# One-block Householder steps: the dot ahead of the pivot's sign on VectorE

## The chip, the cores and the metric

The kernel runs on one core of one Trainium2 chip. The metric is the device time of one execution in microseconds (us), as the median of several runs; a profile of one further execution gives the trace. Engines are named as in the profile: PE (TensorE, matrix products), DVE (VectorE), ACT (ScalarE), POOL (GpSimd), SP (SyncE, which issues the DMAs). Every engine works through its own list of instructions in order; semaphores order them against each other, and also against the same engine's earlier instructions, since an instruction may start before the one ahead has written its result.

## The reference

The input is x (32 x 256 x 128) and a normalised adjacency matrix adj (256 x 256). Two graph layers follow one another, each behind a layer norm and a relu and each added to x. The first needs the eigenvectors of a Laplacian:

```
deg = sum(A, 0) + sum(A, 1) - diag(A)
L_norm = d_inv_sqrt[:, None] * (diag(deg) - A) * d_inv_sqrt[None, :]
_, U = eigh(L_norm)                       # 256 x 256
h = relu(einsum('mn,bnd->bmd', U.T, features) @ W1 + b1)
out = einsum('nm,bmd->bnd', U, h @ W2 + b2)
...                                       # second layer: two graph convolutions, then small LSTMs over windows of 1 to 4 nodes
```

The change lies in the first part of eigh, which brings the symmetric matrix into tridiagonal form.

## The kernel before, in words

The matrix A (256 x 256, float32) lies in SBUF as two blocks of 128 rows. K = 255 Householder steps make it tridiagonal, each step k a chain through four engines. The vector x of a step is what is left of a row; its norm and the sign of its pivot give the reflection, and A is updated on both sides. Steps k = 0 to 126 work on both blocks of rows ("two-block"); from k = 127 on (b0 = 1) only the second block is left ("one-block"), and the slice that is worked on is 127 wide at first and one element narrower in each step. The change touches one-block steps alone.

One step, by the line numbers of the profile:

- L1104 (VectorE) writes x of the step. L700 (TensorE) lays it out as a row in PSUM (xb) and increments xrow_ready; L706 (TensorE) sums its squares, and L490 (ScalarE) takes the root.
- Meanwhile VectorE finishes the update of A that belongs to the step before: L1111 (wk), L1117, L1121 (zc) and L1127, which increments upd1.
- VectorE then takes half, minus or plus 0.5 by the sign of the pivot x0 (L1055), and the dot y = A x (L1060), which the profile shows as two records: the product junk and the read of its accumulator into y. The read increments y1_ready; POOL (ym, L323) and TensorE (L715) go on from y.
- L1078 (VectorE) multiplies root and half, which gives the new off-diagonal element pb. L1082, L1084 (pc), L1087 (reciprocals), L1096 (cx) and L1098 (gqn) follow, with work on POOL beside them, and L1104 writes the next x.

In a two-block step the same lines run, with L1067, L1070 and L1074 in place of L1078 and L1082, and the dot once for each block.

An instruction's waits are written out by hand ahead of it (dve.wait_ge); the order of the instructions on an engine is the order of the program.

Of the kernel before, what the change touches and what calls it, by code (L numbers as in the profile page):

```python
# [19 lines left out]
ALU = mybir.AluOpType  # L20
# [14 lines left out]
def gnn_kernel(nc, x, adj, W1, b1, W2, b2, Wg0, bg0, Wg1, bg1, Wih, Whh, bih, bhh, out):  # L35
# [33 lines left out]
    with ExitStack() as ctx:  # L69
# [923 lines left out]
        def _(dve):  # L993
# [14 lines left out]
            tt, ts, stt = v.tensor_tensor, v.tensor_scalar, v.scalar_tensor_tensor  # L1008
# [36 lines left out]
            for k in range(K):  # L1045
                c0 = k + 1
                b0 = 0 if k < P - 1 else 1
# [3 lines left out]
                x0, s_, y0_ = xb[:, c0:c0 + 1], sb_[:, 0:1], sb_[:, 1:2]  # L1051
                zs, sigma = bank[0][:, 0:2], bank[0][:, 1:2]
                pb, prn, nc_ = NG[:, k, 0:1], RC[:, k, 0:1], RC[:, k, 1:2]
                dve.wait_ge(S["xrow_ready"], k + 1)
                ts(half[:, 0:1], x0, 0.0, 0.5, ALU.is_lt, ALU.subtract).then_inc(S["half_ready"], 1)  # L1055
                for b in reversed(bl):
                    e = P if b == 0 else N
                    if k:
# [3 lines left out]
                if k == SUM_AT[3] + 1:  # L1062
                    dve.wait_ge(S["ln_root"], 1)
                    v.reciprocal(rstd[:], rstd[:]).then_inc(S["ln_rstd"], 1)
                dve.wait_ge(S["half_ready"], k + 1)
                if b0 == 0:
                    tt(half[:, 1:2], half[:, 0:1], x0, ALU.mult).then_inc(S["hx_ready"], 1)  # L1067
# [107 lines left out]
            for s in range(SWEEPS):  # L1175
# [84 lines left out]
                x0, x1, y0, y1 = down[:, 0, 0:w], down[:, 1, 0:w], bank[7][:, 0:w], bank[7][:, w:2 * w]  # L1260
# [283 lines left out]
```

## Time and profile before

| what | us |
|---|---|
| median of 3 runs | 1554.34 (1554.03 to 1554.41) |
| span of the profiled execution | 1552.5 |
| VectorE busy in it | 1231.8 (79%) |
| TensorE matmul busy in it | 1246.1 (80%) |

The span runs from the first to the last instruction of the program in one profiled execution. Of that execution only the span is recorded; the runs that are timed include what lies ahead of the first and behind the last instruction. A busy share is an average over stages: the Householder steps from about 19 to 761 us, the eigenvalue sweeps behind them, then the two layers. What a change in one stage is worth is read from that stage.

### The profile page before, as it was taken

The numbers are of one execution on the slowest core, as the hardware profiler recorded it, in microseconds if no ns is written. First come the engines' busy times: TensorE is split into PE (matmuls) and PEld (weight loads), VectorE is DVE, ScalarE is ACT, GpSimd is POOL, SyncE is SP. The second block draws the span as 40 slices with busy tenths as digits, with TensorE's granted clock in tenths as the row PEclk, the third lists the DMA queues.
The fourth block names the chain that finished last, engine by engine and source line by source line (L and its number), as shares of the span: only waits on it lengthen the run. The fifth ranks groups of instructions, "written<-read, shape, count | busy, mean of one in ns | idle before, by whom it ended". The sixth has DMA issues, their size and how long they took to land.

```text
span 1552.5 us, 25400 instructions
## 1 busy us (share of the span) xinstructions
PE 1246.1 (80%) x5862; PEld 1006.8 (65%) x5862; DVE 1231.8 (79%) x6134; ACT 680.9 (44%) x2428; POOL 356.8 (23%) x1884
## 2 busy tenths in 40 slices
PE   5888888999986667777455665466999999999998
PEld 4666677777764555555334343264778789999997
DVE  7999999988888888888899999996772355555555
ACT  2333333344443444322132543341334587968676
POOL 5233333333345555555300000002000011010100
PEclk9999999999999999999988787787999999999999
DMA  6000000000000000000000000000000000000001
GB/s 177 1 1 1 1 1 1 1 1 1 2 1 1 1 1 1 1 1 1 1 1 0 1 1 0 1 1 1 1 1 1 1 1 1 1 1 28 1 29 55
DMA packets 23404, 12.65 MB, mean 8 GB/s; under 512 B 5075, under 2 KB 22230, under 8 KB 23254
## 3 DMA queue, kind: packets, MB, share of 16 engines
q1 hardware_dynamic: 23254, 11.03, 2.6%
q8 instruction: 48, 0.79, 0.2%
q14 instruction: 102, 0.84, 0.2%
HBM read 6.83 MB, written 4.19 MB: 7 GB/s over the span
## 4 chain that ended last, share of the span: by engine, by line
DVE 56%; PE 32%; issue 9%; ACT 2%; DVEq 1%; DMA 0%; POOL 0%; POOLq 0%
PE bank L888 8%; DVE A L1127 5%; PE bank L890 5%; PE bank L897 4%; DVE RC L1210 4%; DVE O L1218 4%; DVE junk L1060 3%; DVE zc L1121 3%; DVE pa L1206 3%; DVE wk L1111 3%; DVE O L1214 3%; DVE pc L1084 3%; PE pair L888 3%; DVE gqn L1098 2%; DVE A L1117 2%
## 5 line engine op out<-in xcount | busy, mean ns | idle before, releaser
L494 ACT ACTIVATE ncp<-pc,RC 128x2 f32<-128x2 f32 (+1 forms) x254 | 75.0, 295 | 305.6 <-DVE RC L1087 305.6
L715 PE MATMUL bank<-O,y 128*128 128x2 f32 x510 | 142.4, 349 | 65.2 <-DVE y L1060 59.6
L700 PE MATMUL bank<-ident,O 128*128 128x128 f32 x382 | 148.2, 457 | 51.4 <-DVE O L1104 38.2
L645 ACT ACTIVATE H<-bank,gate_b 128x128 f32<-128x128 f32 (+2 forms) x468 | 166.9, 466 | 50.9 <-PE bank L890 37.9
L715 PEld LDWEIGHTS bank<-O,y 128*128 128x128 f32 x510 | 127.8, 311 | 77.6 <-issue 72.0
L700 PEld LDWEIGHTS bank<-ident,O 128*128 128x128 f32 x382 | 60.1, 198 | 139.6 <-DVE O L1104 139.6
L723 PE MATMUL pair<-ident,pc 128*128 128x128 f32 x381 | 145.4, 451 | 4.5 <-DVE pc L1084 1.1
L888 PE MATMUL bank<-O,WlT 128*128 128x128 f32 (+1 forms) x672 | 144.9, 327 | 4.6 <-DVE O L1486 2.8
L323 POOL TENSOR_TENSOR ym<-y,below 128x2 f32<-128x2 f32 (+1 forms) x254 | 49.1, 193 | 351.2 <-DVE y L1070 250.3
L1117 DVE SCALAR_TENSOR_TENSOR A<-pair,cx,A 128x254 f32<-128x254 f32 (+63 forms) x380 | 121.6, 320 | 0.4 <-issue 0.2
L888 PEld LDWEIGHTS bank<-O,WlT 128*128 128x128 f32 x672 | 110.8, 191 | 16.4 <-ACT H L645 8.3
L1127 DVE SCALAR_TENSOR_TENSOR A<-bank,zc,A 128x254 f32<-128x254 f32 (+63 forms) x380 | 111.9, 322 | 4.5
L1511 DVE TENSOR_TENSOR H<-H 128x128 f32<-128x128 f32 (+2 forms) x96 | 33.4, 348 | 91.7 <-ACT H L645 91.6
L438 POOL COPY Wl<-O 128x344 f32<-128x344 f32 (+1 forms) x24 | 16.9, 751 | 373.0 <-DVE O L1491 373.0
L490 ACT ACTIVATE root<-bank 128x1 f32<-128x1 f32 x255 | 43.6, 171 | 134.2 <-PE bank L706 87.8
L890 PE MATMUL bank<-H,WlT 128*128 128x128 f32 (+1 forms) x480 | 98.4, 286 | 0.0
L541 ACT ACTIVATE sgn<-O 128x1024 bf16<-128x1024 f32 (+1 forms) x24 | 32.2, 1341 | 145.5 <-DVE O L1218 145.5
L711 PE MATMUL pair<-O,A 128*128 128x1 f32 x254 | 74.5, 362 | 24.5 <-DVE A L1127 21.0
L775 PE MATMUL pair<-sgn,identb 128*128 128x512 bf16 x28 | 15.3, 548 | 94.1 <-ACT sgn L541 76.4
L1060 DVE CUSTOM_DVE_ANT_0 junk<-A,bank 128x255 f32<-128x255 f32 (+63 forms) x382 | 90.2, 261 | 0.0
L711 PEld LDWEIGHTS pair<-O,A 128*128 128x128 f32 x254 | 63.7, 312 | 35.2 <-DVE A L1127 32.4
L1104 DVE SCALAR_TENSOR_TENSOR O<-cx,gqn,tm 128x2 f32<-128x2 f32 (+1 forms) x254 | 56.3, 222 | 27.0 <-POOL tm L336 0.8
(458 smaller groups left out, 3465.9 us busy)
## 6 DMA issues: line engine op xcount, KB each, us to landing
X<-in_x SPq DMA_DIRECT2D x2, 2048.0 KB, 11.4
out<-X SPq DMA_DIRECT2D x32, 128.0 KB, 1.9
adj_sb<-in_adj SPq DMA_DIRECT2D x1, 256.0 KB, 2.9
W1s<-in_L_gnn_W SPq DMA_DIRECT2D x1, 64.0 KB, 8.9
W2s<-in_L_gnn_W SPq DMA_DIRECT2D x1, 64.0 KB, 3.1
Wg0s<-in_L_gnn_Wg SPq DMA_DIRECT2D x1, 64.0 KB, 2.8
Wg1s<-in_L_gnn_Wg SPq DMA_DIRECT2D x1, 64.0 KB, 2.8
Wl<-in_L_gnn_Wih SPq DMA_DIRECT2D x1, 0.5 KB, 6.5
```

The lines of the kernel that those rows point to most:

```text
L494: a(ncp[:, bs], pc[:, bs], ACT.Identity, scale=RC[:, k, 1:2]).then_inc(S["ncp_ready"], 1)
L645: ins = a(gates[:, q, i, 0:n], gate_at(p, q, i), fn, bias=gate_b[:, p - 1, i:i + 1])
L700: ins = nc.tensor.transpose(xb[:, b * P:(b + 1) * P], R[:, b, k, 0:1].to_broadcast([P, P]), idf)
L711: mm(y01, A[:, 1, 0:P], R[:, 1, k, 0:1], start=True, stop=True).then_inc(S["y01_ready"], 1)
L715: ins = mm(sb_[:, 0:2], y[:, 1:2].to_broadcast([P, P]), R[:, 1, k, :], start=True, stop=(k >= P - 1))
L723: nc.tensor.transpose(prow[:, b * P:(b + 1) * P], pc[:, b:b + 1].to_broadcast([P, P]), idf).then_inc(S["prow1_ready" if b else "prow0_read ...
L888: last = mm(gate_at(p, q, i), WlT[:, 0, p - 1, i, :], window(c, p, t, part), start=True, stop=(t == 0))
L890: last = mm(gate_at(p, q, i), WlT[:, 1, p - 1, i, :], hst_at(p, q, n), start=False, stop=True)
L897: last = mm(bank[dst][:, a_ * N:(a_ + 1) * N], H[:, b, 2 * c + a_, :], M[:, b, :], start=(b == 0), stop=(b == 1))
L1060: v.tensor_tensor_reduce(out=junk2[:, b, c0:e], in0=A[:, b, c0:e], in1=xb[:, c0:e], scale=1.0, scalar=0.0, op0=ALU.mult, op1=ALU.add, accu ...
L1117: stt(out=A[:, b, c0 + 1:e], in0=prow[:, c0 + 1:e], scalar=cx[:, b:b + 1], in1=A[:, b, c0 + 1:e], op0=ALU.mult, op1=ALU.add).then_inc(S["a ...
L1127: stt(out=A[:, b, c0 + 1:e], in0=xb[:, c0 + 1:e], scalar=zc[:, b:b + 1], in1=A[:, b, c0 + 1:e], op0=ALU.mult, op1=ALU.add).then_inc(S["upd ...
```

## The change

In one-block steps the instruction that takes half moves from ahead of the dot to behind it. Its wait for xrow_ready is an instruction of the program of its own, and it stays where it was, so that it now stands directly ahead of the dot's wait for upd1. In two-block steps the order stays as it was. No instruction is added, removed or resized; the same values are computed.

```
                 dve.wait_ge(S["xrow_ready"], k + 1)
-                ts(half[:, 0:1], x0, 0.0, 0.5, ALU.is_lt, ALU.subtract).then_inc(S["half_ready"], 1)
+                if b0 == 0:
+                    ts(half[:, 0:1], x0, 0.0, 0.5, ALU.is_lt, ALU.subtract).then_inc(S["half_ready"], 1)
                 for b in reversed(bl):
                     e = P if b == 0 else N
                     if k:
...
                 if k == SUM_AT[3] + 1:
                     dve.wait_ge(S["ln_root"], 1)
                     v.reciprocal(rstd[:], rstd[:]).then_inc(S["ln_rstd"], 1)
+                if b0:
+                    ts(half[:, 0:1], x0, 0.0, 0.5, ALU.is_lt, ALU.subtract).then_inc(S["half_ready"], 1)
                 dve.wait_ge(S["half_ready"], k + 1)
```

## Rows read from the trace of the kernel before

**Rows 1.** The profile page: the span, and the chain by engine.

```profile
span 1552.5 us, 25400 instructions
...
DVE 56%; PE 32%; issue 9%; ACT 2%; DVEq 1%; DMA 0%; POOL 0%; POOLq 0%
```

**Rows 2.** Busy us and instructions of each engine, clock, DMA; one-block stretch.

```profile
core 0: us, PE busy (x) PEld busy (x) DVE busy (x) ACT busy (x) POOL busy (x), PEclk, DMA share, GB/s
...
451.00:761.00 310.00, 213.54 (x762) 162.97 (x762) 266.83 (x1781) 105.81 (x464) 171.66 (x1016) 1.00 0.00 1
```

**Rows 3.** Instructions on tile half: count, duration ns min/median/max, first and last start.

```profile
L1078 DVE TENSOR_TENSOR NG<-root,half x128: 95/159/191, 451.1 to 761.0; 128x1 f32<-128x1 f32 x128
```

**Rows 4.** Timeline, one step at width 81: start us, duration us, engine, line.

```profile
566.31 0.22 DVE L1104 SCALAR_TENSOR_TENSOR O<-cx,gqn,tm 128x1 f32<-128x1 f32 x1
...
567.03 0.30 DVE L1127 SCALAR_TENSOR_TENSOR A<-bank,zc,A 128x81 f32<-128x81 f32 x1
567.25 0.15 DVE L1055 TENSOR_SCALAR half<-bank 128x1 f32<-128x1 f32 x1
567.32 0.17 ACT L490 ACTIVATE root<-bank 128x1 f32<-128x1 f32 x1 [0.53 <-PE bank L706]
567.37 0.24 DVE L1060 CUSTOM_DVE_ANT_0 junk<-A,bank 128x81 f32<-128x81 f32 x1
567.53 0.08 DVE L1060 DVE_READ_ACCUMULATOR2_ANT y<- 128x1 f32 x1
567.59 0.16 DVE L1078 TENSOR_TENSOR NG<-root,half 128x1 f32<-128x1 f32 x1
...
568.39 0.22 DVE L1098 SCALAR_TENSOR_TENSOR gqn<-RC,bank 128x1 f32<-128x1 f32 x1
...
568.71 0.22 DVE L1104 SCALAR_TENSOR_TENSOR O<-cx,gqn,tm 128x1 f32<-128x1 f32 x1
```

**Rows 5.** Timeline, one step at width 108.

```profile
501.33 0.27 DVE L1060 CUSTOM_DVE_ANT_0 junk<-A,bank 128x108 f32<-128x108 f32 x1
501.53 0.08 DVE L1060 DVE_READ_ACCUMULATOR2_ANT y<- 128x1 f32 x1
501.53 0.15 DVE L1078 TENSOR_TENSOR NG<-root,half 128x1 f32<-128x1 f32 x1
```

**Rows 6.** Timeline, one step at width 50.

```profile
642.65 0.21 DVE L1060 CUSTOM_DVE_ANT_0 junk<-A,bank 128x50 f32<-128x50 f32 x1
642.79 0.08 DVE L1060 DVE_READ_ACCUMULATOR2_ANT y<- 128x1 f32 x1
642.92 0.16 DVE L1078 TENSOR_TENSOR NG<-root,half 128x1 f32<-128x1 f32 x1
```

**Rows 7.** Timeline, one step at width 6.

```profile
747.92 0.22 DVE L1111 SCALAR_TENSOR_TENSOR wk<-pair,gqn,kc 128x1 f32<-128x1 f32 x1
...
748.24 0.22 DVE L1121 SCALAR_TENSOR_TENSOR zc<-cx,wk,ncp 128x1 f32<-128x1 f32 x1
...
748.50 0.22 DVE L1127 SCALAR_TENSOR_TENSOR A<-bank,zc,A 128x6 f32<-128x6 f32 x1
...
748.79 0.17 ACT L490 ACTIVATE root<-bank 128x1 f32<-128x1 f32 x1 [0.90 <-PE bank L706]
748.84 0.08 DVE L1060 DVE_READ_ACCUMULATOR2_ANT y<- 128x1 f32 x1
...
749.06 0.16 DVE L1078 TENSOR_TENSOR NG<-root,half 128x1 f32<-128x1 f32 x1
```

**Rows 8.** Timeline of VectorE, one two-block step.

```profile
301.95 0.15 DVE L1055 TENSOR_SCALAR half<-bank 128x1 f32<-128x1 f32 x1
302.02 0.33 DVE L1060 CUSTOM_DVE_ANT_0 junk<-A,bank 128x174 f32<-128x174 f32 x1
...
302.75 0.21 DVE L1074 SCALAR_TENSOR_TENSOR NG<-half,root,bank 128x2 f32<-128x2 f32 x1
302.99 0.22 DVE L1084 SCALAR_TENSOR_TENSOR pc<-A,NG,y 128x2 f32<-128x2 f32 x1
```

**Rows 9.** Line L1103 in the one-block stretch (DVEq: VectorE's sequencer).

```profile
L1103 DVEq EVENT_SEMAPHORE  x127: 21/21/21, 452.2 to 759.7; - x127
```

More of the change, by code:

```diff
@@ L1054, in _ @@
                 dve.wait_ge(S["xrow_ready"], k + 1)
-                ts(half[:, 0:1], x0, 0.0, 0.5, ALU.is_lt, ALU.subtract).then_inc(S["half_ready"], 1)
+                if b0 == 0:
+                    ts(half[:, 0:1], x0, 0.0, 0.5, ALU.is_lt, ALU.subtract).then_inc(S["half_ready"], 1)
                 for b in reversed(bl):
@@ L1064, in _ @@
                     v.reciprocal(rstd[:], rstd[:]).then_inc(S["ln_rstd"], 1)
+                if b0:
+                    ts(half[:, 0:1], x0, 0.0, 0.5, ALU.is_lt, ALU.subtract).then_inc(S["half_ready"], 1)
                 dve.wait_ge(S["half_ready"], k + 1)
```

## The prediction

> **What bounds the kernel now.** I read the page first: a span of 1552.5 us, and a chain that ended last with 56% VectorE and 32% TensorE [rows 1]. Then the busy time by stage: the one-block Householder steps fill the stretch from 451 to 761 us, 310 us, with VectorE busy for 266.83 us of it and TensorE's granted clock at 1.00 [rows 2]. The group of tile half gives their number: L1078 runs 128 times, from 451.1 to 761.0 us, once in each one-block step [rows 3]. Each step needs the step before, and the sweeps need them all, so what a step gains or loses is gained or lost by the whole run.
>
> Then the timeline of single steps, at four widths of the trailing matrix. The step whose update L1127 is 81 wide takes 2.40 us from one L1104 to the next (566.31 to 568.71) and shows the loop [rows 4]. Two paths run from the write of the next vector (L1104) to the product of root and half (L1078), and they join there. One is VectorE's own order: updates L1117 and L1127, half (L1055), the dot (L1060, two records: the product and the read of its accumulator, called the read below), L1078. The other goes through TensorE and ScalarE and ends with the root (L490). At width 108 L1078 starts with the read at 501.53: VectorE's order binds [rows 5]. At width 81 the root ends at 567.49 and L1078 starts 0.10 later, 0.06 after the read's start [rows 4]. At width 50 L1078 starts 0.13 after the read [rows 6], and at width 6 0.22 after it, again 0.10 after the root's end (748.79 + 0.17 = 748.96; L1078 at 749.06) [rows 7]. So the slack of VectorE in front of L1078 is 0 at width 108 and above, and grows to 0.06, 0.13 and 0.22 as the slices get short. From L1078 to the next L1104 (567.59 to 568.71, 1.12 us) everything hangs on L1078's result: pivot, reciprocal, gqn.
>
> **What half costs where it is now.** Nothing. At width 81 half starts at 567.25, before L1127 has ended (567.33), and the dot starts at 567.37, 0.04 after that end [rows 4]. The dot reads what L1127 wrote and waits for upd1. That the wait and not half holds it is seen in a two-block step, where the block that the dot reads was written one instruction earlier: there the dot starts 0.07 after half's start [rows 8], here 0.12. So half sits in the time in which L1127's write is still under way. Taking it out of there frees the dot from nothing; the gain has an upper bound of 0.04 us a step, if the dot could start at L1127's very end, and I take 0.
>
> **What half costs where it is put.** Behind the dot it has one user, L1078, right behind it. It can start with the read, as L1078 does at width 108 [rows 5]. It takes 0.15 us [rows 4], and L1078 has to wait for its end. A wait on the instruction just ahead costs 0.02 to 0.04 us after its end where it is the instruction's own wait: L1127 starts 0.04 after L1121's end at width 6 (748.24 + 0.22 to 748.50) [rows 7], and L1084 0.03 after L1074's in a two-block step (302.75 + 0.21 to 302.99) [rows 8]. L1078's case is L1084's: two waits, the first of them the late one. So L1078 comes 0.15 + 0.04 = 0.19 us after the read. If half were charged the dearer wait of the next paragraph, it would be 0.25.
>
> **What the change adds without showing it: a second wait on the dot.** Now half takes the wait for xrow_ready and the dot the one for upd1. After, the dot has both, upd1 written second. Where an instruction has two waits and the late one stands second, the trace shows a separate semaphore instruction on VectorE's sequencer for the second, 21 ns long, x127 for L1103 [rows 9], and a later start: L1104 follows gqn's end by 0.10 (568.39 + 0.22 to 568.71) [rows 4], L1121 follows wk's end by 0.10 at width 6 (747.92 + 0.22 to 748.24) [rows 7], though its other wait had long been met. Against 0.04 for a single wait that is 0.06 a step. upd1 is the late one in each step: it belongs to the instruction just ahead. The bounds are 0 (if the dot's waits are kept together) and 0.06; I take 0.06, the nearest rows by form and place. Behind the dot hang half, L1078 and, on POOL and TensorE, ym and the product L715; those two shift by 0.06 while L1078 shifts by more, so they do not end last. The one-time reciprocal at L1065 and the last step add nothing that matters.
>
> **The sum.** L1078 stood s after the read (s: 0, 0.06, 0.13, 0.22); it will stand 0.19 after it, and the read itself comes 0.06 later. A step loses 0.25 - s: 0.25 at width 108 and above, 0.19 at 81, 0.12 at 50, 0.03 at 6. With straight lines between: 20 steps (127 to 108) x 0.25 = 5.0; 27 x 0.22 = 5.9; 31 x 0.155 = 4.8; 44 x 0.075 = 3.3; 6 x 0.02 = 0.1. Together 19.1 us. The steps' root path moves with L1104, so it gives no cover beyond s. On the profiled span that is 1552.5 to 1571.6; the three timed runs have a median of 1554.34, 1.8 us above the span, so the forecast is 1554.34 + 19.1 = 1573.5 us.
>
> **A rule that says otherwise.** At width 81 half starts 0.08 us before L1127's end, and L1127 begins at 567.03 with half 0.22 behind it [rows 4]. The Trainium skill, page "VectorE: DVE Perf Modes", section "The DRAIN you can't avoid", says that the next VectorE instruction starts only when the pipeline of the one ahead has emptied, and that a semaphore between two of them costs nothing extra. By that, half would take its own time in either place and a wait would be free, and the sum would be about zero. The trace differs on the start of half and on the price of a wait.
>
> **The rivals.** (a) The dot's second wait is free. Then a step loses 0.19 - s where that is positive: 20 x 0.19 + 27 x 0.16 + 31 x 0.095 + 29 x 0.03 = 3.8 + 4.3 + 2.9 + 0.9 = 11.9 us, 1566.2 (s goes from 0.13 to 0.22 over 44 steps, so it reaches 0.19 after 29 of them). For it: the dot is a two-record operation of another form than L1104 and L1121. Against: both of these pay it.
> (b) L1078 pays the dear wait on half as well, 0.06 more in nearly all steps: 128 x 0.06 = 7.7, so 26.8 us and 1581. Against: L1084's 0.03.
> (c) Not slower: an order-neutral VectorE. If each instruction holds the engine until its result stands, half costs 0.15 before the dot or behind it, L1078 stays, and only y is earlier. Nothing then waits for y alone by more than a few hundredths, so the time stays at 1554.3. This is what the rule of the Trainium skill named above would make of the change. It decides if half, once behind the dot, delays L1078 by no more than its absence moves the dot forward, that is if the dot starts 0.15 us or more earlier after L1127's start than the 0.34 of now. Against it: half's start inside L1127, and 0.07 between half and dot in the two-block step.
> (d) The dot is freed, and the read comes 0.04 earlier while half is hidden behind the root: at most 0.04 x 128 = 5 us, 1549. Only the narrow steps have such a cover (s of 0.13 and more), and there the root binds L1078, so an earlier read buys nothing.
>
> **How the numbers follow.** Chances: the forecast 0.68, (a) 0.14, (b) 0.09, (c) 0.06, (d) 0.03. The forecast's own range is 1570 to 1576.5, from the 10 ns grain of the rows times 128 steps and from steps that stall for other reasons. Taking in (a) gives 1565 to 1577, which leaves (b), (c) and (d) out. About 0.2%, 3 us, is what a measurement of this kernel can tell from no change: faster 0.03, same 0.06, slower 0.91.
>
> **What would show it right or wrong.** In the profile after: the dot 0.09 to 0.11 us after L1127's end (0.04: rival a), and a semaphore instruction for the wait of L1059; half starting with the read; L1078 0.18 to 0.19 after half's start (0.25: rival b); wide steps 0.2 to 0.25 us longer, the last ones nearly unchanged at about 2.4 us; the stretch 451 to 761 about 19 us longer, and the two-block steps before and the sweeps behind unchanged. The prediction is wrong if the dot starts earlier after L1127's start than 0.34 us, or if the loss doesn't fall with the width.

## The result: slower by 1.8%, more than forecast

The changed kernel takes 1581.75 us (median; 1581.35 to 1582.0), the kernel before 1554.18 us beside it on the same chip. The ratio is 1.0178, 95% interval 1.0163 to 1.0192: 27.6 us slower. The forecast was 1573.5 us with a range of 1565 to 1577. The direction and the place were right; the size, and with it the range, were not.

The page and the busy time by stage after. The span grew by 27.6 us too (1580.1 against 1552.5 [rows 1]).

```profile
span 1580.1 us, 25524 instructions
...
DVE 57%; PE 30%; issue 9%; ACT 2%; DVEq 1%; DMA 0%; POOL 0%; POOLq 0%
```

```profile
core 0: us, PE busy (x) PEld busy (x) DVE busy (x) ACT busy (x) POOL busy (x), PEclk, DMA share, GB/s
19.00:451.00 432.00, 382.76 (x1527) 310.79 (x1525) 389.72 (x2414) 158.52 (x873) 134.96 (x762) 1.00 0.02 5
451.00:788.00 337.00, 219.08 (x762) 163.94 (x762) 275.04 (x1778) 104.66 (x464) 175.89 (x1016) 1.00 0.00 1
788.00:1580.00 792.00, 644.73 (x3547) 528.59 (x3551) 564.91 (x1921) 412.46 (x1085) 36.45 (x71) 0.92 0.02 6
```

The two-block steps still end at 451 us. The one-block stretch now ends at about 788 us instead of 761 [rows 2], with the same 762 matmuls and 8 us more of busy VectorE. What follows it takes as long as before: 793.2 us from the last write of x to the end, against 792.8. So practically the whole loss lies in the 128 one-block steps, and most of it is VectorE waiting.

One step of the changed kernel at width 81, its timeline (start us, duration us). L1130, L1061, L1067, L1081 and L1107 are the lines that were L1127, L1060, L1055, L1078 and L1104 [rows 4].

```profile
579.25 0.22 DVE L1107 SCALAR_TENSOR_TENSOR O<-cx,gqn,tm 128x1 f32<-128x1 f32 x1
...
579.97 0.30 DVE L1130 SCALAR_TENSOR_TENSOR A<-bank,zc,A 128x81 f32<-128x81 f32 x1
580.25 0.17 ACT L490 ACTIVATE root<-bank 128x1 f32<-128x1 f32 x1 [0.53 <-PE bank L706]
580.42 0.24 DVE L1061 CUSTOM_DVE_ANT_0 junk<-A,bank 128x81 f32<-128x81 f32 x1
580.58 0.08 DVE L1061 DVE_READ_ACCUMULATOR2_ANT y<- 128x1 f32 x1
580.58 0.15 DVE L1067 TENSOR_SCALAR half<-bank 128x1 f32<-128x1 f32 x1
580.77 0.17 DVE L1081 TENSOR_TENSOR NG<-root,half 128x1 f32<-128x1 f32 x1
...
581.90 0.22 DVE L1107 SCALAR_TENSOR_TENSOR O<-cx,gqn,tm 128x1 f32<-128x1 f32 x1
```

The step takes 2.65 us (579.25 to 581.90) where it took 2.40. The update ends at 580.27 and the dot starts 0.15 later; before it was 0.04. Half starts with the read, L1081 0.19 after half, 0.35 after the root's end (580.42): the root no longer binds. From L1081 to L1107 it is 1.13 us, as before (1.12). At width 6 the dot again comes 0.15 after the update's end (775.11), and L1081 0.18 after the read instead of 0.22, so what this step loses, it loses ahead of the dot:

```profile
774.89 0.22 DVE L1130 SCALAR_TENSOR_TENSOR A<-bank,zc,A 128x6 f32<-128x6 f32 x1
...
775.26 0.16 DVE L1061 CUSTOM_DVE_ANT_0 junk<-A,bank 128x6 f32<-128x6 f32 x1
775.35 0.08 DVE L1061 DVE_READ_ACCUMULATOR2_ANT y<- 128x1 f32 x1
775.35 0.15 DVE L1067 TENSOR_SCALAR half<-bank 128x1 f32<-128x1 f32 x1
775.53 0.17 DVE L1081 TENSOR_TENSOR NG<-root,half 128x1 f32<-128x1 f32 x1
```

The new semaphore instruction is there, once a step, on the line of the wait for upd1 (group of line L1060, VectorE's sequencer):

```profile
L1060 DVEq EVENT_SEMAPHORE  x127: 21/21/21, 453.4 to 787.9; - x127
```

Over all steps the median gap from the update's end to the dot is 0.144 us; before it is 0.034. The second wait, written last and met last, costs 0.11 us, where the forecast had taken 0.06.

### The profile page after: what moved, and what is told of

The parts are those of the page before. It is cut to its first block, busy times and chain, and to the rows that moved or that the text cites. A ratio compares the mean times of both kernels' runs of the same rounds, so it can differ in the third digit from the quotient of the medians.

```text
span 1580.1 us, 25524 instructions
## 1 busy us (share of the span) xinstructions
PE 1253.3 (79%) x5858; PEld 1008.6 (64%) x5862; DVE 1239.8 (78%) x6134; ACT 679.8 (43%) x2428; POOL 361.7 (23%) x1884
## 4 chain that ended last, share of the span: by engine, by line
DVE 57%; PE 30%; issue 9%; ACT 2%; DVEq 1%; DMA 0%; POOL 0%; POOLq 0%
PE bank L888 8%; DVE A L1130 6%; PE bank L890 5%; PE bank L897 4%; DVE RC L1213 4%; DVE junk L1061 3%; DVE O L1221 3%; DVE zc L1124 3%; DVE wk L1114 3%; DVE pa L1209 3%; DVE O L1217 3%; DVE pc L1087 3%; PE pair L888 3%; DVE gqn L1101 2%; DVE A L1120 2%
## 5 line engine op out<-in xcount | busy, mean ns | idle before, releaser
L1130 DVE SCALAR_TENSOR_TENSOR A<-bank,zc,A 128x254 f32<-128x254 f32 (+63 forms) x380 | 111.6, 321 | 4.5
L1061 DVE CUSTOM_DVE_ANT_0 junk<-A,bank 128x255 f32<-128x255 f32 (+63 forms) x382 | 89.7, 259 | 19.5 <-DVE A L1130 1.5
L723 PEld LDWEIGHTS pair<-ident,pc 128*128 128x128 f32 x381 | 69.4, 222 | 22.9 <-DVE pc L1087 22.7
L1107 DVE SCALAR_TENSOR_TENSOR O<-cx,gqn,tm 128x2 f32<-128x2 f32 (+1 forms) x254 | 56.2, 221 | 27.9 <-POOL tm L336 1.8
```

What stands on the lines that cost most here:

```text
L723: nc.tensor.transpose(prow[:, b * P:(b + 1) * P], pc[:, b:b + 1].to_broadcast([P, P]), idf).then_inc(S["prow1_ready" if b else "prow0_read ...
L1061: v.tensor_tensor_reduce(out=junk2[:, b, c0:e], in0=A[:, b, c0:e], in1=xb[:, c0:e], scale=1.0, scalar=0.0, op0=ALU.mult, op1=ALU.add, accu ...
L1130: stt(out=A[:, b, c0 + 1:e], in0=xb[:, c0 + 1:e], scalar=zc[:, b:b + 1], in1=A[:, b, c0 + 1:e], op0=ALU.mult, op1=ALU.add).then_inc(S["upd ...
```

## The experiments

**The two waits of the dot in the other order.** The changed kernel with upd1 written first:

```
-dve.wait_ge(S["xrow_ready"], k + 1)
 if b0 == 0:
+    dve.wait_ge(S["xrow_ready"], k + 1)
...
 dve.wait_ge(S["upd1" if b else "upd0"], k)
+if b0:
+    dve.wait_ge(S["xrow_ready"], k + 1)
```

> The changed kernel, but ahead of the one-block dot the wait for upd1 is written first and the one for xrow_ready second. Theory A (half behind the dot costs 0.185 us minus the slack, and the dot's second wait costs 0.11 us, not the 0.06 of the forecast): the dot comes 0.03 to 0.04 us after the end of the update instead of 0.14, and the kernel takes 1566 us, 12 us above the kernel before, the sum of 0.185 minus s over the steps. Rival B (a wait is cheap in either order, and half's new place costs all of it): the dot stays 0.14 behind the update and the time at 1581.

Measured: 1568.36 us against 1554.88, ratio 1.0087 (1.0073 to 1.0101). One step at width 81:

```profile
574.90 0.30 DVE L1132 SCALAR_TENSOR_TENSOR A<-bank,zc,A 128x81 f32<-128x81 f32 x1
575.18 0.17 ACT L490 ACTIVATE root<-bank 128x1 f32<-128x1 f32 x1 [0.53 <-PE bank L706]
575.23 0.24 DVE L1063 CUSTOM_DVE_ANT_0 junk<-A,bank 128x81 f32<-128x81 f32 x1
575.40 0.08 DVE L1063 DVE_READ_ACCUMULATOR2_ANT y<- 128x1 f32 x1
575.40 0.15 DVE L1069 TENSOR_SCALAR half<-bank 128x1 f32<-128x1 f32 x1
575.58 0.17 DVE L1083 TENSOR_TENSOR NG<-root,half 128x1 f32<-128x1 f32 x1
```

The semaphore instruction is there still, now for the wait of xrow_ready, which is the second (group of line L1062):

```profile
L1062 DVEq EVENT_SEMAPHORE  x127: 21/21/21, 453.3 to 774.4; - x127
```

The dot starts 0.03 after the update's end (575.20), though it has two waits still and the program has as many instructions. Half the loss is gone with the order of two lines. What stays, 13.5 us, is half's own place: 0.18 from the read to L1083. Theory A gave 12; rival B (1581) is out.

**The wait alone.** The kernel before, half in its old place, and the dot with a second wait that has long been met:

```
 for b in reversed(bl):
     e = P if b == 0 else N
+    if b0:
+        dve.wait_ge(S["xrow_ready"], k + 1)
     if k:
         dve.wait_ge(S["upd1" if b else "upd0"], k)
```

> The kernel before, half in its old place, with one wait more ahead of the one-block dot: xrow_ready again, which half has already waited for, and upd1 second. Theory A: the dot starts 0.14 us after the update's end instead of 0.035, the steps lose 0.11 minus the slack where that is positive, 5.4 us over the stage, so 1559.6. Rival B: a wait that has long been met costs nothing, 1554.

Measured: 1562.02 us against 1554.88, ratio 1.0047 (1.0034 to 1.0061), 7.1 us, where theory A gave 5.4 and B nothing. One step at width 81:

```profile
572.35 0.30 DVE L1129 SCALAR_TENSOR_TENSOR A<-bank,zc,A 128x81 f32<-128x81 f32 x1
572.57 0.15 DVE L1055 TENSOR_SCALAR half<-bank 128x1 f32<-128x1 f32 x1
...
572.79 0.24 DVE L1062 CUSTOM_DVE_ANT_0 junk<-A,bank 128x81 f32<-128x81 f32 x1
```

Half has been done for 0.07 us when the dot starts, 0.14 after the update's end (572.65). A wait on something that was met long ago is not free when it is written ahead of the wait that is late.

The two parts cost 13.5 and 7.1 us by themselves and 27.6 together, not 20.6. The slack s is why: each part alone has it as cover, and both together have it once. By the prices the parts come to 12 and 5.4 us and both to 25.6; each measurement lies 1.5 to 2 us above its sum, which is about what the long steps below add.

**The form of the dot.** The changed kernel with the dot as a standard instruction that accumulates:

```
-v.tensor_tensor_reduce(out=junk2[:, b, c0:e], in0=A[:, b, c0:e], in1=xb[:, c0:e], scale=1.0, scalar=0.0, op0=ALU.mult, op1=ALU.add, accum_out=y[:, b:b + 1])
+if b0:
+    stt(out=junk2[:, b, c0:e], in0=A[:, b, c0:e], scalar=1.0, in1=xb[:, c0:e], op0=ALU.mult, op1=ALU.mult, accum_out=y[:, b:b + 1])
...                                                   (two-block steps as before)
```

> The changed kernel, with the one-block dot made by a scalar_tensor_tensor that accumulates instead of the tensor_tensor_reduce, which is a custom instruction. Same two waits, same place. Theory A1 (the dearer second wait belongs to the custom instruction, which takes longer to leave the sequencer): the product starts 0.065 us after the semaphore instruction, as L1104, L1111, L1121 and L1082 do, instead of 0.105, and the kernel is some 4 to 5 us faster than the changed one, 1577, if its own duration stays. Rival A2 (it belongs to the place: the update just ahead, or xrow_ready): it stays at 0.105, 1581.

Measured: 1578.28 us, ratio 1.0151 (1.0137 to 1.0165) against 1.0178 of the changed kernel: about 4 us less. One step at width 82:

```profile
576.40 0.30 DVE L1134 SCALAR_TENSOR_TENSOR A<-bank,zc,A 128x82 f32<-128x82 f32 x1
...
576.82 0.24 DVE L1062 SCALAR_TENSOR_TENSOR junk<-A,bank 128x82 f32<-128x82 f32 x1
```

The product starts 0.12 after the update's end (576.70), with the same two waits. From the semaphore instruction to the product the median over the steps is 0.073 us, where the custom instruction had 0.105 and the four standard places of these steps have 0.066 to 0.078. So most of what the forecast lacked (0.03 of 0.05) belongs to the instruction's form, theory A1; the place accounts for under 0.01.

**Every late wait first.** If the order of two waits is worth 0.06 us, the kernel before has several such pairs of its own. No instruction is moved here, only waits:

```
-half_ready, root_ready            +root_ready, half_ready            (L1078; likewise hx and root at L1074)
-xm_ready, pb_ready                +pb_ready, xm_ready                (L1082)
-ym_ready, c_ready                 +c_ready, ym_ready                 (L1093; on POOL: yb and c, xm and c)
-cx_ready or t_ready, gq_ready     +gq_ready, cx_ready or t_ready     (L1104)
-kc_ready, prow_ready              +prow_ready, kc_ready              (L1111)
-ncp_ready, w_ready                +w_ready, ncp_ready                (L1121; on ScalarE: p and c)
```

> The kernel before with no instruction moved: wherever an instruction of the Householder steps has two waits, the one that the trace shows to be met last is written first (root ahead of half at L1078, pb ahead of xm at L1082, c ahead of ym or yb at tm, gq ahead of cx or t at L1104, prow ahead of kc at L1111, w ahead of ncp at L1121, c ahead of p for ncp on ScalarE, c ahead of xm for cx on POOL). Theory A: each such place on the chain gives back 0.065 us; L1082 and L1104 in 127 steps, root in some 90 narrow ones, L1093 and L1104 in 127 two-block steps: 1515 to 1535 us. Rival B (the order of the waits means nothing): 1554.

Measured: 1543.77 us against 1554.88, ratio 0.9928 (0.9916 to 0.9941). Faster, but short of what was expected: narrow steps fell by 0.05 us, and wide ones rose by 0.05. There, with the rest ahead of its time, yb and tm on POOL had become the late ones, and their waits now stood second. One step at width 81:

```profile
561.08 0.19 POOL L333 TENSOR_TENSOR yb<-ym,sy 128x1 f32<-128x1 f32 x1
...
561.34 0.22 DVE L1100 SCALAR_TENSOR_TENSOR gqn<-RC,bank 128x1 f32<-128x1 f32 x1
561.41 0.19 POOL L336 TENSOR_TENSOR tm<-yb,RC 128x1 f32<-128x1 f32 x1
...
561.70 0.22 DVE L1106 SCALAR_TENSOR_TENSOR O<-cx,gqn,tm 128x1 f32<-128x1 f32 x1
```

tm starts 0.14 after yb's end (561.27), and L1106, the write of x, 0.10 after tm's end (561.60), which is later than gqn's (561.56).

**The same, with three pairs put right.**

```
 one-block, tm on POOL:   -c_ready, yb_ready    +yb_ready, c_ready
 one-block, L1104:        -gq_ready, t_ready    +t_ready, gq_ready
 two-block, L1070:        -y_part, y01_ready    +y01_ready, y_part
```

> The kernel before with the waits' order changed again: as in late_wait_first, except that in one-block steps tm on POOL keeps yb ahead of c and L1104 keeps t ahead of gq (there yb and tm came late once the rest was faster), and in two-block steps L1070 has y01 ahead of the read's semaphore. Theory A (whatever is met last must be written first, and late_wait_first had three places the wrong way round): wide one-block steps fall from 2.55 to about 2.44 us or below, two-block steps lose another 0.03 to 0.06, 1532 to 1541 us in all. Rival B (late_wait_first has reached what orders can give): 1544.

Measured: 1535.62 us against 1554.99, ratio 0.9876 (0.9859 to 0.9892), 19.4 us faster than the kernel before and the fastest of all that ran. One step at width 3, where the root binds:

```profile
737.37 0.17 ACT L490 ACTIVATE root<-bank 128x1 f32<-128x1 f32 x1 [0.91 <-PE bank L706]
737.37 0.08 DVE L1060 DVE_READ_ACCUMULATOR2_ANT y<- 128x1 f32 x1
737.57 0.16 DVE L1080 TENSOR_TENSOR NG<-root,half 128x1 f32<-128x1 f32 x1
```

L1080 follows the root's end (737.54) by 0.03; before it was 0.10 [rows 7]. The two-block steps gave back 9.5 us in all, the one-block steps 9.3: the wide ones nothing (2.50 us at widths near 120 and 2.44 near 105, as before), the narrow ones 0.13. What holds the wide ones was not tried.

**The long steps.** By the prices above the loss should be 25 to 26 us, not 27.6 (see below). Some steps are longer than their neighbours: measured from one write of x to the next, against the median of the sixteen steps around it, 12 steps of the kernel before are over 0.1 us longer, 2.9 us together, and 20 of the changed one, 4.9 us. One step in both is that of the one-time reciprocal. Both kernels ran once more unaltered.

> The changed kernel once more, unaltered, for the steps that are longer than their neighbours by over 0.1 us (20 of them, 5.1 us, against 12 and 3.0 us before). Theory A (they belong to places of the program): the same steps, k = 149, 155, 162, 168 and so on, and again about 5 us. Rival B (chance): other steps, another sum.

> The kernel before once more, unaltered, for the same steps. Theory A: again some 12 long steps with 3 us, the same k. Rival B: another number, as likely 5 us as 3.

Measured: 1582.64 and 1555.15 us. The changed kernel has the same 20 steps again with 5.0 us, the kernel before 10 of its 12 with 2.7 us. So these are places of the program, and the change accounts for 2 us through them. One of them, in the changed kernel:

```profile
547.42 0.32 DVE L1130 SCALAR_TENSOR_TENSOR A<-bank,zc,A 128x93 f32<-128x93 f32 x1
...
548.23 0.25 DVE L1061 CUSTOM_DVE_ANT_0 junk<-A,bank 128x93 f32<-128x93 f32 x1 [0.50 <-DVE A L1130]
```

The dot starts 0.49 after the update's end (547.74) instead of 0.15, with everything that it waits for there.

## Why the prediction was wrong

**The direction, and half's two places: right.** Half was free ahead of the dot: with it gone the dot came no earlier, 0.03 to 0.04 after the update's end, where its waits stand in the good order. Behind the dot it starts with the read, and its user follows 0.19 after it, as summed. The loss falls with the width: the median step is 0.28 us longer at widths of 112 to 127, 0.19 at 48 to 63 and 0.09 in the last 16. The forecast for the last ones, nearly none, was too low by the next point.

**The second wait: the step that failed.** The forecast saw it and named its mechanism, and took 0.06 us a step, "the nearest rows by form and place", with 0.06 as the upper bound as well. It measured 0.11. The rows were near by place but not by form: L1104 and L1121 are standard instructions, the dot is a custom one (CUSTOM_DVE_ANT in [rows 4]), and no row of before showed such an instruction held by a semaphore instruction. Rival (a) of the forecast even pointed at the other form, but as a reason for a lower price only. With 0.30 - s in place of 0.25 - s the forecast's own table gives 20 x 0.30 + 27 x 0.27 + 31 x 0.205 + 44 x 0.125 + 6 x 0.07 = 25.6 us; the measured loss is 27.6, and the long steps are the other 2.

**The long steps: not seen.** The chain before shows 9% "issue" [rows 1], and the forecast set them aside as stalls "for other reasons". They are the same in kind before and after. That more of them show because the slack s is gone explains little of it: the delays themselves, read on VectorE's records as in the last section, sum to 2.9 us before and 4.8 us after, and what the steps hid of them fell only from 0.5 to 0.2. The two experiments with one part of the change each have nearly as many long steps as both together: the swapped kernel 19 with 4.5 us, the wait alone 17 with 4.4. What these have in common with the changed kernel is one record more a step on VectorE's list, the second wait's semaphore instruction: 20 instead of 19. So the growth goes with the record, which moves the delays to other instructions of the step. This is argued from the traces; no run changed the number of records alone.

**The rivals.** (a) is out: the dot's second wait is dearer, not free. (b), with 1581, came nearest by its number and is wrong by its mechanism: L1081 follows half by 0.19, not 0.25. (c) and (d) are out: the dot was not held by half. The Trainium skill, page "VectorE: DVE Perf Modes", section "The DRAIN you can't avoid", from which the prediction took its rule for (c), limits it in the same place: a next instruction that is not held starts earlier. The trace agrees: half started 0.08 us before L1127's end [rows 4]. So the prediction was wrong to count half's early start as a difference from that section. Its other sentence, that a semaphore between two VectorE instructions costs nothing extra, holds here for a single wait at best: the order of two waits alone moved the loss by 14 us, from 27.6 to 13.5. That a second wait becomes an instruction of its own is in the Trainium skill, page "Perfetto Trace Analysis", section "Identifying Dependency Chains": where an instruction waits for several engines, additional conditions may be put into EventSemaphore instructions ahead of it. The trace agrees: the dot waits for TensorE (xrow_ready) and VectorE (upd1), and the wait for upd1 stands as a semaphore instruction, x127, at L1060.

**The range.** It took its upper end from a bound of 0.06 that was no bound. An unseen pair of form and place should have been given a multiple of the nearest price.

## What to carry to other kernels

Where an instruction has two waits, write the one that is met last first: here the first written stayed with the instruction (0.03 to 0.04 us after the end of what it waited for) and the second became a semaphore instruction ahead of it (0.10, and 0.14 ahead of a custom instruction). Moving an instruction also moves its waits: what half did ahead of the dot, beside its own work, was to take the wait for xrow_ready off the dot. And in a chain of dependent short steps, an instruction that stands in the shadow of another's write is free; behind it, with its user next, it costs its whole length wherever no slack covers it.

## What the runs showed of the hardware that was not expected

Held by the semaphore instruction ahead of it, a custom VectorE instruction starts 0.105 us after that one's start, a standard one 0.066 to 0.078 (medians over the steps).

The long steps come at a fixed distance in VectorE's list. Counting all its records, the sequencer's among them, the ten longest gaps of the changed kernel from 530 us on lie 128, 384, 128, 128, 384, 128, 128, 384 and 128 records apart. In the kernel before seven of the eight longest lie at multiples of 128 too (128, 128, 512, 256, 256, 256); the other one, at 600.4 us, does not. Going on in steps of 128, the one-block stretch of the changed kernel has 20 such places, and 19 of the records there start 0.15 to 0.37 us late against the median of the same two records in the other steps. The kernel before has 19 places, and 11 of the records are late, by 0.12 to 0.37. Whether it is late goes with which record it is: with 19 records a step the places walk through all the records of a step, and some of these show no delay; with 20 they come back to the same five, which from 495 us on are late each time. The dot is one of the five.

The trace's DMA packets show what goes with these places. A packet of 8 KB of the instruction queue (q14 on the page after: packets, MB, share of the engines) starts 0.6 to 1.0 us after each of the 20 records, and 0.4 to 1.0 us after each of the 19 of the kernel before, the late ones and the others.

```profile
q14 instruction: 103, 0.84, 0.2%
```

The late record starts before the packet does, so it did not wait for that packet to land. That the fetching of instructions delays the record is argued from this coincidence and was not tried. The Trainium skill, page "Runtime: NRT & Kernel Launch", section "Instruction fetch mechanics", has the instruction buffer refilled in blocks of 16 KiB, which are 256 instructions, and the cost mostly hidden. By that size of an instruction the packets of 8 KB hold 128 (an estimate from the page's figures), which is the distance seen; that it is mostly hidden is not so here, with up to 0.37 us at a place.
